# Second layer of a four-layer graph network: edge weights from a biased exp, a cap, a mask and a rounding

**Profile.** The page is one execution under the profiler, slowest core; times in us unless marked ns, Lnnn a source line. Parts: engine busy times, 40 slices in busy tenths (PEclk is TensorE's granted clock), DMA queues, the critical chain, the costliest instruction groups (busy, mean ns, idle before and its releaser), DMA issues.

```text
span 896.8 us, 14000 instructions
## 1 busy us (share of the span) xinstructions
PE 837.6 (93%) x4776; PEld 587.8 (66%) x4776; DVE 470.0 (52%) x996; ACT 343.8 (38%) x575; POOL 114.5 (13%) x231
## 2 busy tenths in 40 slices
PE   6989999999986999989899899999998999999897
PEld 5868888888876678777776455466565454555343
DVE  4556666666655866878687443622124320111655
ACT  3444545545443644545455212333224231212200
POOL 1002212112115200101011121100000100000243
PEclk9989999999997999999999999999999999999999
DMA  4122222122210000000000200000000000000011
GB/s 123 49 94 94 62 79 91 49 94 65 75 35 7 14 1 1 1 1 0 0 0 0 77 0 0 1 1 0 0 0 24 1 1 0 0 0 1 12 41 41
DMA packets 15021, 25.43 MB, mean 28 GB/s; under 512 B 3728, under 2 KB 10000, under 8 KB 14992
## 3 DMA queue, kind: packets, MB, share of 16 engines
q1 hardware_dynamic: 14992, 25.05, 8.9%
HBM read 22.95 MB, written 2.10 MB: 28 GB/s over the span
## 4 chain that ended last, share of the span: by engine, by line
PE 67%; issue 22%; DVE 4%; POOL 4%; DMA 1%; ACT 1%; SPq 0%; POOLq 0%; ACTq 0%; DVEq 0%
PE ps L633 10%; PE ps L518 10%; PE ps L751 9%; PE ps L729 7%; PE ps L554 7%; PE ps L779 6%; PE ps L557 3%; PE ps L760 3%; PE ps L541 3%; PE ps L716 3%; PE ps L478 2%; PE ps L529 2%; POOL x L420 1%; PE ps L502 1%; POOL rstd L374 1%
## 5 line engine op out<-in xcount | busy, mean ns | idle before, releaser
L633 PE MATMUL ps<-adjT,x 128*128 (+1 forms) x768 | 173.7, 380 | 7.4 <-DVE x L1273 3.8
L633 PEld LDWEIGHTS ps<-adjT,x 128*128 128x128 f16 x768 | 71.6, 98 | 93.0 <-issue 6.0
L554 PE MATMUL ps<-sup,PT_hi 128*128 128x512 f32 x256 | 95.1, 402 | 3.0 <-DVE PT_lo L1027 3.0
L658 PE MATMUL ps<-H_hi,es_hi 128*128 128x258 f32 x256 | 76.3, 298 | 9.7 <-DVE es_lo L1027 6.5
L751 PE MATMUL ps<-adjT,G 128*128 x384 | 83.6, 379 | 0.4 <-ACT hf L973 0.4
L1027 DVE TENSOR_TENSOR hh_lo<-hf,hh_hi 128x512 fp32r<-128x512 f32 x32 | 22.2, 692 | 116.6 <-ACT hf L973 116.6
L817 ACT ACTIVATE PT_hi<-ps 128x512 fp32r<-128x512 f32 x64 | 36.5, 596 | 109.7 <-PE ps L541 109.7
L557 PE MATMUL ps<-sup,PT_lo 128*128 128x256 f32 x256 | 73.7, 298 | 0.0
L658 PE MATMUL ps<-H_hi,es_lo 128*128 128x258 f32 x256 | 72.4, 283 | 0.0
L658 PE MATMUL ps<-H_lo,es_hi 128*128 128x258 f32 x256 | 72.3, 282 | 0.0
L751 PEld LDWEIGHTS ps<-adjT,G 128*128 128x128 f16 x384 | 37.3, 98 | 45.3 <-issue 0.9
(11 more groups left out here) (204 smaller groups left out, 1637.6 us busy)
## 6 DMA issues: line engine op xcount, KB each, us to landing
adjf<-in_adj SPq DMA_DIRECT2D x32, 512.0 KB, 4.3
x<-in_x SPq DMA_DIRECT2D x4, 512.0 KB, 7.5
out<-adjf SPq DMA_DIRECT2D x16, 128.0 KB, 1.7
adjf<-in_L_gnn_W SPq DMA_DIRECT2D x1, 1024.0 KB, 5.3
W1f<-in_L_gnn_W SPq DMA_DIRECT2D x1, 512.0 KB, 3.6
adjf<-in_L_gnn_W SPq DMA_DIRECT2D x1, 512.0 KB, 3.7
we<-in_L_gnn_edge_w SPq DMA_DIRECT2D x1, 256.0 KB, 4.0
w0x<-in_L_gnn_weight SPq DMA_DIRECT2D x1, 256.0 KB, 3.8
```

The lines of the kernel that those rows point to most:

```text
L554: ins = mm(bank(7), PT[HI][:, jt, :], sup[:, jt, :], start=(jt == 0), stop=(jt == T - 1))
L633: ins = mm(bank(4 + f), x16[:, part, jt, f * P:(f + 1) * P], adjT[:, jt, bass.ds(b * CB, CB)], start=(jt == 0 and part == HI), stop=(jt == ...
L658: ins = mm(bank(k, D + 2), es[p][:, jt % RE, k * P:(k + 1) * P], H[q][:, jt, :], start=(jt == 0 and (p, q) == (HI, HI)), stop=(jt == T - 1 ...
```

**Timings so far.**

- median of 3 runs: 899.15 us (897.91 to 899.26)
- profiled execution's own time: span 896.8 us
- TensorE matmul, busy: 837.6 us (93%)
- VectorE, busy: 470.0 us (52%)
- ScalarE, busy: 343.8 us (38%)
- second layer, TensorE at work on it: 309.4 to about 482 us
- its stretch 366 to 410 us (one block): TensorE, VectorE, ScalarE busy: 40.70, 34.57, 21.59 us
- granted TensorE clock there: 1.00
- spacing of a pair's 24 matmuls: 0.12 us
- block 0: last projection matmul starts; VectorE's sums with biases and gates: 345.44 us; 345.06 to 347.1 us
- tanh of the gates (ScalarE, 128x8); the four scalings by the gate: 0.21 us; 1.69 us
- ScalarE, 128x512 copy: 0.60 us
- end of block 0: the three small operations and four joins that make z: 353.39 to 355.65 us

**Computes.**

```python
def _L1_gnn_ref(x, adj_a, adj_b, W_sa, a_sa, W_gcnb, b_gcnb, Wa, ba, Wb, bb):
    type_sum_a = adj_a @ x
    ...
    attn_a = sigmoid(concatenate([type_sum_a, x], axis=1) @ Wa.T + ba)   # attn_b alike
    h = x @ W_sa
    s_left, s_right = h @ a_sa[0, :Hd], h @ a_sa[0, Hd:]
    scores = s_left[:, None] + s_right[None, :]
    e = where(adj_a != 0, exp(-leaky_relu(scores, 0.01)), 0.0)
    attn = e / (sum(e, axis=1, keepdims=True) + 1e-05)
    x_a = attn @ h
    x_b = adj_b @ (x @ W_gcnb) + b_gcnb
    return sigmoid(attn_a * x_a + attn_b * x_b)
```

**Patch.** Before, VectorE turns the mask into 0 or a huge number (nb), adds left and right score and takes the maximum with it (tm), and ScalarE takes the exp twice: rounded to es_hi and in float32 to ef. VectorE subtracts. After, ScalarE takes exp(-0.99 * left + bias) for each tile, with -0.99 times the right score as bias (sr); VectorE caps at 1 and multiplies with the mask (ef); ScalarE copies it, rounded, to es_hi; VectorE subtracts as before.

```diff
+            ts(sr[:, :], ex[:, :, 0], STEEP, None, ALU.mult).then_inc(sr_ready, 1)    # VectorE, once
 ScalarE:
             def edge_exp(b, pair):
-                n, s = b * PAIRS + pair, slice(2 * pair % RE, 2 * pair % RE + 2)
-                act.wait_ge(tm_ready, 2 * (n + 1))
+                n = b * PAIRS + pair
+                wait_from(act, ef_ready, n + 1 - RE // 2)
+                pause(act, turns)
+                for jt in (2 * pair, 2 * pair + 1):
+                    run(tm[:, jt % RE, :], slrow[:, bass.ds(b * CB, CB)], ACT.Exp, scale=STEEP, bias=sr[:, jt:jt + 1]) \
+                        .then_inc(tm_ready, 1)
+
+            def edge_high(b, pair):
+                n, s = b * PAIRS + pair, slice(2 * pair % RE, 2 * pair % RE + 2)
+                act.wait_ge(ef_ready, n + 1)
                 wait_from(act, e_used, n + 1 - RE // 2)
-                run(es[HI][:, s, :], tm[:, s, :], ACT.Exp, scale=SLOPE - 1.0)
-                wait_from(act, es_lo, n + 1 - RE // 2)
-                run(ef[:, s, :], tm[:, s, :], ACT.Exp, scale=SLOPE - 1.0).then_inc(ef_ready, 1)
+                run(es[HI][:, s, :], ef[:, s, :], ACT.Copy).then_inc(es_hi, 1)
 ScalarE, block1(b):
                     edge_exp(b, pair)
+                    edge_high(b, pair - 1)
                     if pair == 6:
                         for f in range(KD):
                             agg_high(0, b, f)
                 gates(b)
                 if not (isinstance(b, int) and b == B - 1):
                     edge_exp(b + 1, 0)
+                edge_high(b, PAIRS - 1)
                 gated(b)
                 if not (isinstance(b, int) and b == B - 1):
                     edge_exp(b + 1, 1)
+                    edge_high(b + 1, 0)
-            act.wait_ge(p1_lo, P1_SPLITS)
+            act.wait_ge(sr_ready, 1)
+            act.wait_ge(p1_hi, P1_GROUPS)
             edge_exp(0, 0)
             edge_exp(0, 1)
+            edge_high(0, 0)
 VectorE:
-            def edge_scores(b, pair):
-                j0 = 2 * pair
-                own.link(ts(nb[:, :, :], adjT[:, j0:j0 + 2, bass.ds(b * CB, CB)], -1.0, -FAR, ALU.add, ALU.mult))
-                wait_from(dve, ef_ready, b * PAIRS + pair + 1 - RE // 2)
-                for jt in (j0, j0 + 1):
-                    stt(tm[:, jt % RE, :], slrow[:, bass.ds(b * CB, CB)], ex[:, jt, 0:1], nb[:, jt % 2, :],
-                        ALU.add, ALU.max).then_inc(tm_ready, 1)
-                dve.wait_ge(tm_ready, 2 * (b * PAIRS + pair + 1))
+            def edge_masked(b, pair):
+                n, j0, s = b * PAIRS + pair, 2 * pair, slice(2 * pair % RE, 2 * pair % RE + 2)
+                wait_from(dve, es_lo, n + 1 - RE // 2)
+                dve.wait_ge(tm_ready, 2 * (n + 1))
+                stt(ef[:, s, :], tm[:, s, :], 1.0, adjT[:, j0:j0 + 2, bass.ds(b * CB, CB)], ALU.min, ALU.mult) \
+                    .then_inc(ef_ready, 1)
             def edge_low(b, pair):
-                dve.wait_ge(ef_ready, n + 1)
-                wait_from(dve, e_used, n + 1 - RE // 2)
+                dve.wait_ge(es_hi, n + 1)
                 low(es[LO][:, s, :], ef[:, s, :], es[HI][:, s, :]).then_inc(es_lo, 1)
```

More of the change, by code:

```diff
@@ L83, in build @@
     BIG = 9.0e15
-    FAR = 1.0e38
     EPS = 1e-5
     SLOPE = 0.01
+    STEEP = SLOPE - 1.0
     XS = 2048.0
@@ L187, in build @@
         ex = sb(lay1, "ex", [P, T, 4])
+        sr = sb(lay1, "sr", [P, T])
         vj = sb(lay1, "vj", [P, T, 1])
@@ L197, in build @@
         main1 = ExitStack()
-        nb = sb(main1, "nb", [P, 2, CB], BF16)
         tm = sb(main1, "tm", [P, RE, CB])
@@ L274, in build @@
         w_exp, H_ready = sem("w_exp"), sem("H_ready")
-        tm_ready, ef_ready, es_lo, e_used = sem("tm_ready"), sem("ef_ready"), sem("es_lo"), sem("e_used")
+        tm_ready, ef_ready, es_hi, es_lo = sem("tm_ready"), sem("ef_ready"), sem("es_hi"), sem("es_lo")
+        e_used, sr_ready = sem("e_used"), sem("sr_ready")
         g_mm, g_ev, gate_tanh, gate_ready = sem("g_mm"), sem("g_ev"), sem("gate_tanh"), sem("gate_ready")
@@ L1238, in residual @@
                     normed(T + n, k % 2, tile(x, n))
-            LINKS1 = PAIRS + TB + 3 + 2 * TB
+            LINKS1 = TB + 3 + 2 * TB
             def block1(b):
@@ L1246, in block1 @@
                 for pair in range(2, PAIRS):
-                    edge_scores(b, pair)
+                    edge_masked(b, pair)
                     if pair > 2:
@@ L1257, in block1 @@
                 if not last:
-                    edge_scores(b + 1, 0)
+                    edge_masked(b + 1, 0)
                 make_gates(b)
@@ L1266, in block1 @@
                 if not last:
-                    edge_scores(b + 1, 1)
+                    edge_masked(b + 1, 1)
                     edge_low(b + 1, 1)
@@ L1274, in conv_low @@
                     .then_inc(conv_lo, 1)
-            edge_scores(0, 0)
-            edge_scores(0, 1)
+            edge_masked(0, 0)
+            edge_masked(0, 1)
             edge_low(0, 0)
```

**Forecast.** The prediction took TensorE to set the second layer's time, with ScalarE's order at block ends delaying it. Its terms, -0.7 + 3.4 + 0.8 + 0.3 = +3.8 us, gave 903.0 us, range 898.3 to 906.5.

**Effect.** The edit cost 0.69% of the run time.

The changed kernel takes 904.74 us (median of 4 runs, 903.1 to 905.7) against 898.53 us before (median of 4, 896.91 to 899.26; three of them gave the 899.15 above); the ratio is 1.0069, with a 95% interval of 1.0052 to 1.0087. It is slower by 6.2 us. Its profiled execution has a span of 901.3 us against 896.8, 4.5 us more, and that execution is the fastest of the four.

The account below looks back on a forecast made before the run.

Parts of the forecast that it names:

- VectorE saves about 20 us, but only TensorE's waits of 9.7 us can come back: In the second layer VectorE's work falls by about 20 us; at most TensorE's 9.7 us of waits can come back.
- at the end of block 0 the weights of pair 7 come 2.0 us late: At block 0's end, pair 7's rounding behind the tanh stalls TensorE 2.0 us; z comes 3.4 later; layer start gains 0.7.
- the next two blocks add 0.4 each: In the next two blocks, stalls of about 2 us replace older ones (0.7 to 1.2): net +0.4 us each.
- the last block adds 0.3: The layer's last block, which has no following block, was to add +0.3 us.
- The sum: Over the second layer: -0.7 + 3.4 + 0.8 + 0.3 = +3.8 us.
- The way to the other side: ScalarE reaches the block boundary early enough that only mid-block waits vanish: about 894 us; chance of faster 0.17.

**Why the prediction held, and which of its terms were off.**

The main cause of the outcome, 904.74 us against 898.53, is where ScalarE's two new roundings stand at the end of a block of 512 nodes: that of pair 7, the block's last, behind the tanh of the gates, and that of the next block's pair 0 behind the scalings by the gate. With both moved up, ahead of the tanh and ahead of the scalings, and nothing else changed, the kernel took 888.07 us. Before the change VectorE could subtract for pair 7 at once; after it, the rounding that comes first had to wait for a tanh that had to wait for VectorE. The forecast of 903.0 us rested on this cause; that its sum of +3.8 us came near what was measured was in part luck, as its terms show.

- **Step: VectorE saves about 20 us, but only TensorE's waits of 9.7 us can come back.** The saving was right (39.0 us against 58.8 busy). The bound was too low. With both roundings moved up the kernel is 11.3 us faster than before, and with VectorE's load given back on top it took 897.73. A wait costs more than its row, as the last one of the changed kernel shows:

```profile
482.69 0.28 PE L659 MATMUL ps<-H_lo,es_hi 128*128 128x258 f32 x1
482.81 0.28 PE L659 MATMUL ps<-H_hi,es_lo 128*128 128x258 f32 x1
483.42 0.39 PE L659 MATMUL ps<-H_hi,es_hi 128*128 128x258 f32 x1 [0.33 <-DVE es_lo L1039]
483.64 0.28 PE L659 MATMUL ps<-H_lo,es_hi 128*128 128x258 f32 x1
```

The row counts it from the end of the matmul before, 0.28 us after its start, where matmuls otherwise start 0.12 apart; and the first two behind it start 0.22 us apart. That is 0.16 + 0.10 = 0.26 us more, a refill. Ten waits fit it twice. From its first matmul to its last the attention takes 165.3 us with the load given back and 156.3 without; of these 9.0 us the waits are 6.4 and ten refills 2.6. Before the change it took 166.8 us; of the 10.5 us to 156.3 its waits are 7.7 and ten refills 2.6.

- **Step: at the end of block 0 the weights of pair 7 come 2.0 us late, z (the block's joined result, which frees the banks for the next block) releases TensorE 3.4 us late, and the layer's start gains 0.7.** This is where the mechanism was read, and it was right. The wait before pair 7 was 1.55 us; the matmuls behind z began at 358.06 instead of 355.80, 2.26 later, where 3.4 - 0.7 = 2.7 was forecast. The layer's first attention matmul came 0.78 us sooner, at 314.07. Inside the chain two terms were off and partly made up for each other: two exps of 128x512 in a row took 1.32 to 1.33 us where 1.15 was taken for them, and the scalings by the gate began at 350.60, 1.1 us sooner than taken.

- **Step: the next two blocks add 0.4 each, with stalls of about 2 us in place of older ones.** This step failed. They added 2.29 and 0.82 us, 2.3 more than forecast. The waits before pair 7 were 2.40 each, some 0.8 more for the two. The waits for z were only 0.63 and 0.62, because TensorE had been slowed in between: the granted clock was 0.58 at 396 to 400 us, and pair 7's 24 matmuls took from 395.70 to 400.19, 4.49 us, where full clock needs about 3.0. That time hid in the wait for z: the step from pair 7's first matmul to the next pair 0's was 8.75 us, and 8.66 in block 0, where pair 7 ran at full clock (7.72 in block 1 before the change). Behind the first wait for z nothing hid it: the 24 matmuls from 358.06 took 4.48 us, which is 1.5 us of the 2.3. The prediction had no term for the clock, which was at 1.00 in the whole layer before.

- **Step: the last block adds 0.3.** It gave 0.7 us back, up to the last attention matmul: the wait in mid block, 0.46 before (0.7 with its refill), was gone; a wait of 0.33 before pair 7 came, and the rest is not told apart.

- **The sum.** Of +3.8 us forecast, the profiled execution shows +4.7 up to the last attention matmul and +4.5 in the span, and the medians +6.2. The errors of the terms, -0.4 for block 0 with the start, +2.3 for the middle blocks and -1.0 for the last, cancelled in part, and that was luck. The other three executions took 904.07 to 905.7 us, with a mean granted clock of 0.976 to 0.978 over the kernel against 0.979 for the profiled one. That fits more time at the low clock in them, in this layer or ahead of it: in the profiles of the seven kernels here the first attention matmul starts anywhere from 313.4 to 317.4 us, latest where the clock had been lowest (0.92 from 200 to 309 us). They left no trace, so this stays open.

- **The way to the other side,** in which ScalarE reaches the boundary early enough and the time falls to about 894 us, did not happen: ScalarE had time to spare (it idled 3.65 us before the tanh), but its program held it there. With both roundings moved up that gain was there, and larger (888.07 us).

In the Trainium skill, "TensorE: Matmul & The Clock Gate", section "What's actually happening", the array has two clock levels, 1.2 and 2.4 GHz, and a monitor sets one by how busy the array has been lately. The trace agrees with the levels: behind the wait of 2.40 us matmuls of 258 columns start 0.12 us apart at first and then 0.21 to 0.22 us apart, and the granted clock from 398 to 400 us is 0.50.

**What to carry to other kernels.**

When work moves to another engine, write down what stands ahead of it in that engine's program and what those instructions wait for. Average load did not show it here: ScalarE was busy 39% of the time, and two roundings standing behind a tanh and four scalings that wait for someone else cost 16.7 us, more than the 20 us of VectorE work saved could bring in (11.3). Put first what is ready and what the bottleneck engine needs next; where a change makes a kernel slower and the saved time does not show, look for such an inversion before giving up the change, as the same arithmetic in another order was here 1.3% faster than the kernel before.

**What was not expected of the hardware.**

Behind waits of TensorE of about 2 us, in a layer where it is otherwise busy, its granted clock fell in some cases. A fall cost 24 matmuls 4.5 us instead of 3.0. Over the seven profiles it came in this layer behind waits of 1.74, 2.04, 2.40 (three times), 2.83 (twice) and 3.12 us, and not behind waits of 1.55, 1.56, 1.79, 1.84, 1.86, 1.87, 2.39 and 2.86. These overlap, so the length of the wait is not the whole condition; what else it is was not tried. The fall also came at different points: behind the three waits of 2.40 us the slow matmuls begin with the fourth, the eighth and the thirteenth, behind those of 2.83 with the first. It does not need the new arithmetic: in the kernel before with one subtraction put later, it came behind 1.74 and 3.12 us. TensorE's matmuls of the changed kernel around one fall, in the timeline:

```profile
395.70 0.39 PE L659 MATMUL ps<-H_hi,es_hi 128*128 128x258 f32 x1 [2.40 <-DVE es_lo L1039]
395.92 0.28 PE L659 MATMUL ps<-H_lo,es_hi 128*128 128x258 f32 x1
396.04 0.28 PE L659 MATMUL ps<-H_hi,es_lo 128*128 128x258 f32 x1
...
397.09 0.42 PE L659 MATMUL ps<-H_hi,es_hi 128*128 128x258 f32 x1
397.31 0.42 PE L659 MATMUL ps<-H_lo,es_hi 128*128 128x258 f32 x1
...
400.07 0.28 PE L659 MATMUL ps<-H_hi,es_lo 128*128 128x258 f32 x1
```

A slow stretch also cost nothing in two places, behind pair 7 of blocks 1 and 2: TensorE would have waited for z anyway, and the lower clock only shortened that wait (0.63 and 0.62 us, against 2.04 in block 0, where pair 7 ran at full clock).
